# Fourth layer's attention: the other half of each head for the rotary embedding, copied by the sync engine's DMAs instead of projected a second time

## The chip, the cores and the metric

One core of one Trainium2 chip runs the whole program in one launch. Its engines work side by side, each through its own list of instructions in order: PE (TensorE, matrix products), DVE (VectorE), ACT (ScalarE), POOL (GpSimd) and SP (SyncE, which here only issues DMAs). Semaphores hold them together. The metric is the device time of the program in microseconds (us), lower is better.

## The reference, cut to what matters

A decoder of four layers works on 32 sequences of 64 tokens and 128 channels; each layer has self-attention, cross-attention and a feed-forward part. The fourth layer's self-attention has 16 heads of 64 channels, with a rotary embedding on q and k:

```python
def _rope(x, sin, cos):
    d = x.shape[-1] // 2
    x_hi, x_lo = (x[..., :d], x[..., d:])
    y_lo = x_lo * cos + x_hi * sin
    y_hi = x_hi * cos - x_lo * sin
    return jnp.concatenate([y_lo, y_hi], axis=-1)
...
proj = x @ W_in.T + b_in
...
q = _rope(q, sin, cos)
k = _rope(k, sin, cos)
att = jnp.einsum('bhqd,bhkd->bhqk', q, k) * jnp.asarray(scale, x.dtype)
...
att = jax.nn.softmax(att, axis=-1)
y = jnp.einsum('bhqk,bhkd->bhqd', att, v)
...
return y @ W_out.T + b_out
```

So each channel of a rotated head needs the projected channel itself, times a cosine, and the channel 32 places away in the same head, times a sine.

## The kernel before, in words

The fourth layer's self- and cross-attention is `program_d3`. It runs in four rounds (`g`), each over 8 sequences; a round has two streams (`s` = 0 and 1) of 4 sequences, 256 tokens each, and `take_turns` lets the two streams alternate step by step. Every engine has a `program_d3` of its own, written as a generator whose `yield`s are the steps; what an engine runs is the steps of its own generators in that fixed order. Banks of PSUM are handed over with `claim` and `fill` on PE's side and `take` and `done` on the reader's; `wait_read` waits until a reader is done with a bank.

The 16 heads are worked in two halves of 8, `heads8(0)` and `heads8(1)`, called h0 and h1 below. The steps of a half are: projection of q, projection of k, values v, scores with the softmax, transposes of the probabilities, mix with v, transposes of the mix, output. `in_step(heads8(0), heads8(1), 4)` starts h1 four steps behind h0, so that h1's projections stand among h0's transposes and mixes. Channels lie on the 128 partitions, two heads to a tile, four tiles (`c`) to a half; tokens lie along the free axis.

For the rotation PE projects each tile twice (`full`): with the weights `w3q` (or `w3k`) and with `w3qs` (`w3ks`), the same weights with the two halves of every head exchanged, prepared on the host. DVE reads both banks with one operation each, which adds the bias and multiplies by a table (sine into `t_a`, cosine into `t_b`, three slots each), and POOL adds the two into `qk3`. The signal `ready` counts these additions, 16 in a round and stream; the scores wait for the last of a half. `qk3` lies in the block region_b, the weights in the block wd, the biases in vecs and the sine and cosine tables in consts, and those are the names that a profile row shows.

## Time and profile before

| | |
|---|---|
| median of three runs | 1589.04 us (1586.34, 1589.04, 1589.16) |
| the profiled execution | 1583.29 us, of which its span 1581.5 us |
| mean granted TensorE clock, share of full speed | 0.795 |
| busy, share of the span: PE / DVE / ACT / POOL | 68% / 61% / 33% / 28% |
| chain that ended last: PE / DVE / ACT / POOL / DMA | 47% / 27% / 7% / 6% / 6% |
| the four rounds of the fourth layer's attention | about 1035 to 1458 us of the span |

The profile is one execution. Its span is the time from its first instruction to its last; the rows below it all come from that execution, while runs are compared by their medians. Rows of the timeline put several like instructions together (x8), and a product in single precision stands as two rows of PE.

### The profile page before, as it was taken

How to read it: one execution, taken by the hardware profiler on the slowest of the kernel's cores; microseconds unless marked ns; L12 is line 12 of the kernel's file. 1: busy time of each engine (PE TensorE's matmuls, PEld its weight loads, DVE VectorE, ACT ScalarE, POOL GpSimd, SP SyncE). 2: the span in 40 equal slices, each digit the busy share in tenths (PEclk: the TensorE clock that was granted, in tenths of full speed). 3: DMA queues.
4: the chain of work that ended last, by engine and by line, in shares of the span. 5: the costliest groups of instructions: out<-in, count | busy, mean ns of one | idle time of the engine just before them, and what ended most of it. 6: DMA issues, size and time to landing. Idle time of an engine off the chain costs nothing.

```text
span 1581.5 us, 27085 instructions
## 1 busy us (share of the span) xinstructions
PE 1083.3 (68%) x10287; PEld 881.9 (56%) x10287; DVE 961.1 (61%) x2664; ACT 527.6 (33%) x1141; POOL 437.1 (28%) x575
## 2 busy tenths in 40 slices
PE   4626534894878949395646358768799899898552
PEld 2515413763667626395535247657677677676451
DVE  6595877566665676323677401178697797796711
ACT  1534534461634525031202035402513315125120
POOL 2021101041431414203324130077152251341223
PEclk7656565995969969597757579979999999899676
DMA  9000100000000000273000148610000000002053
GB/s 309 14 14 1 34 1 7 2 15 1 2 12 11 8 1 1 107 235 131 25 16 19 53 161 267 204 26 17 16 2 1 8 2 8 1 1 107 11 142 88
DMA packets 66288, 82.22 MB, mean 52 GB/s; under 512 B 17705, under 2 KB 53233, under 8 KB 65905
## 3 DMA queue, kind: packets, MB, share of 16 engines
q1 hardware_dynamic: 62064, 72.09, 14.6%
q0 software_dynamic: 4096, 8.40, 1.8%
q8 instruction: 84, 1.38, 0.4%
q14 instruction: 44, 0.35, 0.1%
HBM read 65.13 MB, written 15.34 MB: 51 GB/s over the span
## 4 chain that ended last, share of the span: by engine, by line
PE 47%; DVE 27%; ACT 7%; DMA 6%; POOL 6%; issue 5%; SPq 0%; DVEq 0%; POOLq 0%; ACTq 0%
PE psum L545 38%; PE psum L549 9%; DMA region_a<-e_dram 4%; POOL sorted_dram L2439 2%; DVE stats L1455 2%; DVE region_b L2056 1%; DVE soft L1843 1%; DVE mx L1846 1%; ACT L1132 1%; POOL sorted_dram L2497 1%; ACT mT L1142 1%; POOL region_a L2501 1%; ACT region_b L1142 1%; DVE mv L1459 1%; DVE region_b L1455 1%
## 5 line engine op out<-in xcount | busy, mean ns | idle before, releaser
L545 PE MATMUL psum<-xnT,wd 128*128 128x256 f32 x568 | 149.2, 416 | 6.0 <-DVE soft L1843 4.5
L2326 POOL TENSOR_TENSOR veps<-mv,eps 128x2 f32<-128x2 f32 (+1 forms) x60 | 12.5, 208 | 432.4 <-DVE mv L1459 432.2
L545 PEld LDWEIGHTS psum<-xnT,wd 128*128 128x128 f32 x568 | 113.7, 208 | 27.5 <-DVE soft L1843 8.1
L1132 ACT ACTIVATE soft<-soft 128x512 f32<-128x512 f32 (+1 forms) x110 | 67.0, 616 | 165.0 <-POOL soft L2374 143.9
L549 PE MATMUL psum<-consts,xn 128*128 128x128 f32 x88 | 25.8, 403 | 140.2 <-DVE xn L1465 139.6
L2374 POOL TENSOR_TENSOR soft<-soft,mx 128x512 f32<-128x512 f32 x64 | 66.7, 1042 | 148.5 <-DVE mx L1846 148.5
L545 PE MATMUL psum<-region_b,region_a 128*128 128x128 f32 (+1 forms) x696 | 93.9, 294 | 17.3 <-DMA region_a<-e_dram 16.4
L2416 POOL TENSOR_TENSOR region_b<-t_a,t_b 128x256 f32<-128x256 f32 x128 | 92.2, 727 | 38.9 <-DVE t_b L2045 32.2
L545 PEld LDWEIGHTS psum<-region_b,region_a 128*128 128x128 f32 (+1 forms) x696 | 85.0, 205 | 25.3 <-DMA region_a<-e_dram 21.3
L549 PEld LDWEIGHTS psum<-consts,xn 128*128 128x128 f32 x88 | 14.9, 170 | 150.5 <-issue 139.5
L1136 ACT ACTIVATE probsT<-psum 128x512 f32<-128x512 f32 (+1 forms) x134 | 71.1, 557 | 83.1 <-PE psum L549 82.5
L549 PE MATMUL psum<-consts,soft 128*128 128x128 f32 (+1 forms) x432 | 70.2, 291 | 34.2 <-DVE soft L1660 14.9
L549 PE MATMUL psum<-consts,region_a 128*128 128x128 f32 x240 | 51.7, 339 | 58.9 <-DVE region_a L1745 24.2
L2199 DVE COPY region_b<-psum 128x128 f32<-128x128 f32 x58 | 16.9, 292 | 112.1 <-PE psum L545 112.1
L1136 ACT ACTIVATE xnT<-psum 128x256 f32<-128x256 f32 (+2 forms) x41 | 16.9, 423 | 199.7 <-PE psum L549 199.3
L549 PE MATMUL psum<-consts,region_b 128*128 128x128 f32 (+1 forms) x130 | 35.1, 338 | 62.5 <-DMA region_b<-sorted_dram 42.8
L549 PEld LDWEIGHTS psum<-consts,soft 128*128 128x128 f32 (+1 forms) x432 | 47.0, 143 | 52.4 <-issue 29.8
L549 PEld LDWEIGHTS psum<-consts,region_a 128*128 128x128 f32 x240 | 31.6, 160 | 73.5 <-issue 27.9
L2439 POOL DMA_INDIRECT sorted_dram<-region_a,mlw x48 | 47.2, 983 | 82.1 <-DVE mlw L2167 68.9
L2045 DVE SCALAR_TENSOR_TENSOR t_a<-psum,vecs,consts 128x256 f32<-128x256 f32 x128 | 61.5, 480 | 10.0 <-PE psum L545 6.3
L545 PE MATMUL psum<-wd,xnT 128*64 128x256 f32 (+5 forms) x464 | 60.1, 358 | 9.0 <-DVE xnT L1911 9.0
L1136 ACT ACTIVATE region_b<-psum 128x128 f32<-128x128 f32 (+3 forms) x94 | 37.5, 399 | 81.4 <-PE psum L549 59.8
(462 smaller groups left out, 2837.3 us busy)
## 6 DMA issues: line engine op xcount, KB each, us to landing
region_a<-e_dram SPq DMA_DIRECT2D x39, 514.0 KB, 4.6
region_a<-e_dram SPq DMA_DIRECT2D x19, 768.0 KB, 5.2
wd<-wd_dram SPq DMA_DIRECT2D x1, 4454.0 KB, 24.2
region_b<-e_dram SPq DMA_DIRECT2D x1, 4096.0 KB, 13.6
y_sorted_dram<-region_b SPq DMA_DIRECT2D x58, 64.0 KB, 4.3
region_b<-sorted_dram SPq DMA_DIRECT2D x13, 256.0 KB, 3.1
sorted_dram<-hpad SPq DMA_DIRECT2D x1, 3072.0 KB, 13.1
region_c<-sorted_dram SPq DMA_DIRECT2D x12, 256.0 KB, 3.6
```

Source lines behind the costliest of these rows:

```text
L545: return nc.tensor.matmul(o, l, r, start=start, stop=stop)
L549: return nc.tensor.transpose(o, i, ident[0:n, 0:n])
L1132: own.did(nc.scalar.activation(o, i, f, **k), sig_)
L1136: B.done(own, g, key, nc.scalar.activation(o, view(b) if view else b, f, **k))
L1142: ins = nc.scalar.activation(W.mT[:, r, :], b[:, 0:N2], ACT.Identity, scale=C["headmask"][:, r:r + 1], **({"bias": bias[:, r:r + 1]} if bi ...
L1455: own.did(V.bn_stats(W.stats[:, j, :], src[:, j, :]))
L1459: own.did(V.bn_aggr(W.mv[:, j, :], W.stats[:, j, :]), norm_sig(ph, "var") if j == W.T - 1 else None)
L2045: D_.done(own, g, (t, "p", k, c, i), V.scalar_tensor_tensor(heads(buf[:, n % 3, :], B2), heads(b[:, 0:N2], B2), C[names[i]][:, 4 * hh + c: ...
L2199: R_.done(own, 0, (name, "y", k), V.tensor_copy(slot_y[k % RING], b[:, 0:P]))
L2374: own.did(G.tensor_tensor(p, p, bc(m.unsqueeze(3), [P, 2, 4, SEQ]), ALU.subtract), stage(d, "shift", s))
L2416: own.did(G.tensor_tensor(W.qk3[:, k, c, :], W.t_a[:, n % 3, :], W.t_b[:, n % 3, :], ALU.add), stage("d3", "ready", s))
L2439: G.indirect_dma_start(sorted_dram, row[t], xn_keep[:, t, :], None).then_inc(scattered(), 16)
```

## The change

The second projection goes: `w3qs`, `w3ks` and their biases leave the weights. PE projects q and k once, two tiles to a bank (`project`). ACT moves each bank with the bias into `qk3`. SP then copies `qk3` into a second buffer, `W.turned`, with the 32-partition halves of every head exchanged: four DMAs of 32 partitions by 1024 columns (128 KB) for each of q and k, each stream and each half of the heads, 32 in a round (`turn_halves`). POOL multiplies `qk3` by the cosine in place, DVE multiplies `W.turned` by the sine in place and adds it to `qk3`; each of these operations covers all four tiles, 1024 columns. `t_a` and `t_b` become one buffer, `t_ab`, of which four slots serve as `turned` of k. The sine table's sign is exchanged on the host. `ready` now counts 4 in a round and stream. The diff, cut to its core:

```diff
-       ("w3q", 1024), ("w3qs", 1024), ("w3k", 1024), ("w3ks", 1024), ("w3v", 1024), ("w3o", 1024),
+       ("w3q", 1024), ("w3k", 1024), ("w3v", 1024), ("w3o", 1024),
...
-           "d3": {"xn": 4, "var": 2, "rstd": 2, "max": 4, "shift": 4, "exp": 8, "rowgroup": 3, "ready": 16}}
+           "d3": {"xn": 4, "var": 2, "rstd": 2, "max": 4, "shift": 4, "exp": 8, "rowgroup": 3, "ready": 4}}
...
-        t_a = sb("t_a", [P, 3, TOK])
-        t_b = sb("t_b", [P, 3, TOK])
+        t_ab = sb("t_ab", [P, 6, TOK])
+        t_a, t_b = t_ab[:, 0:3, :], t_ab[:, 3:6, :]
+        halves_turned = sb("halves_turned", [P, HALVES, 4, N2])
...
+            W.turned = [halves_turned[:, i, :, :], t_ab[:, 0:4, N]]
...
-                    for k, names in enumerate((("w3q", "w3qs"), ("w3k", "w3ks"))):
-                        for c in range(4):
-                            for i in range(2):
-                                o = P * (4 * hh + c)
-                                full(D_, g, (t, "p", k, c, i), C[names[i]][:, o:o + P], W.xnT, "dve")
-                        yield
+                    def project(k, name):
+                        for i in range(2):
+                            b = D_.claim(pe, g, (t, "p", k, i), "act")
+                            for c in range(2):
+                                o = P * (4 * hh + 2 * i + c)
+                                ins = mm(b[:, N2 * c:N2 * c + N2], C[name][:, o:o + P], W.xnT)
+                            D_.fill(g, (t, "p", k, i), ins)
+
+                    project(0, "w3q")
+                    yield
+                    project(1, "w3k")
...
-                    pe.wait_ge(QK.sem, QK.at(g, 8 * hh + 7))
+                    pe.wait_ge(QK.sem, QK.at(g, 2 * hh + 1))
...
+                    def project(k, name):
+                        if hh:
+                            D_.take(act, g, (("l3a", s, 0), "s", 1))
+                        for i in range(2):
+                            b = D_.take(act, g, (t, "p", k, i))
+                            for c in range(2):
+                                ins = nc.scalar.activation(W.qk3[:, k, 2 * i + c, :], b[:, N2 * c:N2 * c + N2], ACT.Identity,
+                                                           bias=C[name][:, 4 * hh + 2 * i + c:4 * hh + 2 * i + c + 1])
+                                if c == 0:
+                                    own.did(ins)
+                            D_.done(own, g, (t, "p", k, i), ins)
+
+                    project(0, "b3q")
+                    yield
+                    project(1, "b3k")
...
-                    for k, names in enumerate((("b3q", "b3qs"), ("b3k", "b3ks"))):
-                        for c in range(4):
-                            n = 8 * hh + 4 * k + c
-                            if n >= 3:
-                                dve.wait_ge(QK.sem, QK.at(g, n - 3))
-                            for i, (buf, table) in enumerate(((W.t_a, "sinF" if k else "sinFq"), (W.t_b, "cosF" if k else "cosFq"))):
-                                b = D_.take(dve, g, (t, "p", k, c, i))
-                                D_.done(own, g, (t, "p", k, c, i), V.scalar_tensor_tensor(
-                                    heads(buf[:, n % 3, :], B2), heads(b[:, 0:N2], B2), C[names[i]][:, 4 * hh + c:4 * hh + c + 1],
-                                    bc(C[table].unsqueeze(1), [P, B2, SEQ]), ALU.add, ALU.mult))
-                        yield
...
+                    for k, table in enumerate(("sinFq", "sinF")):
+                        wait_load(dve, ("turned", s, k), 2 * g + hh, 4)
+                        turned = W.turned[k].rearrange("p c (q t) -> p c q t", q=B2)
+                        own.did(V.tensor_tensor(turned, turned, bc(C[table].unsqueeze(1).unsqueeze(1), [P, 4, B2, SEQ]), ALU.mult))
+                    own.sync()
+                    for k in range(2):
+                        COS = sig(("d3_cos", s), 4)
+                        dve.wait_ge(COS.sem, COS.at(g, 2 * hh + k))
+                        own.did(V.tensor_tensor(W.qk3[:, k, :, :], W.qk3[:, k, :, :], W.turned[k], ALU.add), QK)
...
-                    for k in range(2):
-                        if hh and not k:
-                            D_.take(pool, g, (("l3a", s, 0), "s", 1))
-                        for c in range(4):
-                            n = 8 * hh + 4 * k + c
-                            D_.wait_read(pool, g, (t, "p", k, c, 1))
-                            own.did(G.tensor_tensor(W.qk3[:, k, c, :], W.t_a[:, n % 3, :], W.t_b[:, n % 3, :], ALU.add),
-                                    stage("d3", "ready", s))
-                        yield
+                    yield
+                    yield
+                    for k, table in enumerate(("cosFq", "cosF")):
+                        wait_load(pool, ("turned", s, k), 2 * g + hh, 4)
+                        plain = W.qk3[:, k, :, :].rearrange("p c (q t) -> p c q t", q=B2)
+                        own.did(G.tensor_tensor(plain, plain, bc(C[table].unsqueeze(1).unsqueeze(1), [P, 4, B2, SEQ]), ALU.mult),
+                                sig(("d3_cos", s), 4))
...
+            def turn_halves(g, hh, s):
+                W, t = HALF[s], ("l3a", s, hh)
+                for k in range(2):
+                    if hh:
+                        QK = stage("d3", "ready", s)
+                        sp.wait_ge(QK.sem, QK.at(g, k))
+                    for i in range(2):
+                        D_.wait_read(sp, g, (t, "p", k, i))
+                    for r in range(0, P, 32):
+                        dma(W.turned[k][r:r + 32, :, :], W.qk3[r ^ 32:(r ^ 32) + 32, k, :, :], ("turned", s, k), 4)
+
+            for g in range(GROUPS):
+                for hh in range(2):
+                    for s in range(HALVES):
+                        turn_halves(g, hh, s)
+                if g + 1 < GROUPS:
+                    for s in range(HALVES):
+                        D_.take(sp, g, (("l3x", s), "v"))
+                    load_ctxT("ctxT_d", g + 1)
...
-    t["sinF"] = np.sin(ang) * np.where(r % 64 < 32, 1, -1)[:, None]
+    t["sinF"] = np.sin(ang) * np.where(r % 64 < 32, -1, 1)[:, None]
```

Where it moves instructions is shown at three places. On DVE, the first half of a round, h0, before: after the layer norm's last operation stand 32 rotation operations (the first and last two are shown), the v additions of both streams, and then the softmax.

```order
L2045 SCALAR_TENSOR_TENSOR t_a<-psum,vecs,consts 128x256
L2045 SCALAR_TENSOR_TENSOR t_b<-psum,vecs,consts 128x256
...
L2045 SCALAR_TENSOR_TENSOR t_a<-psum,vecs,consts 128x256
L2045 SCALAR_TENSOR_TENSOR t_b<-psum,vecs,consts 128x256
L2056 TENSOR_TENSOR region_b<-psum,vecs 64x8x64 x8
L1843 TENSOR_TENSOR soft<-psum,consts 128x8x64
L1846 TENSOR_REDUCE mx<-soft 128x8
```

On DVE, the same place after the change:

```order
L1854 TENSOR_TENSOR xg<-xg,vecs 128x256
L2070 TENSOR_TENSOR region_b<-psum,vecs 64x8x64 x4
L2079 TENSOR_TENSOR halves_turned<-halves_turned,consts 128x1024
L2079 TENSOR_TENSOR t_ab<-t_ab,consts 128x4x256
L2084 TENSOR_TENSOR region_b<-region_b,halves_turned 128x4x256
L2084 TENSOR_TENSOR region_b<-region_b,t_ab 128x4x256
L2070 TENSOR_TENSOR region_b<-psum,vecs 64x8x64 x4
L2079 TENSOR_TENSOR halves_turned<-halves_turned,consts 128x1024
L2079 TENSOR_TENSOR t_ab<-t_ab,consts 128x4x256
L2084 TENSOR_TENSOR region_b<-region_b,halves_turned 128x4x256
L2084 TENSOR_TENSOR region_b<-region_b,t_ab 128x4x256
L1866 TENSOR_TENSOR soft<-psum,consts 128x8x64
```

The rotation has become eight operations of 1024 columns, four for each stream, and they have moved from ahead of the v additions to behind them, ahead of the first softmax operation (the L1866 row, L1843 before).

On DVE, the second half, h1, before: the rows from the last rotation operation ahead of the row sums (rs) of h0 up to the v additions of h1.

```order
L2045 SCALAR_TENSOR_TENSOR t_b<-psum,vecs,consts 128x256
L2069 TENSOR_REDUCE rs<-soft 128x8 x2
L2071 RECIPROCAL rs<-rs 128x16
L2045 SCALAR_TENSOR_TENSOR t_a<-psum,vecs,consts 128x256
...
L2045 SCALAR_TENSOR_TENSOR t_b<-psum,vecs,consts 128x256
L2076 TENSOR_TENSOR region_c<-psum,rs 128x512 x2
L2056 TENSOR_TENSOR region_b<-psum,vecs 64x8x64 x8
L1843 TENSOR_TENSOR soft<-psum,consts 128x8x64
```

The same place after the change, from the last softmax operation of h0 on:

```order
L1869 TENSOR_REDUCE mx<-soft 128x8
L2092 TENSOR_REDUCE rs<-soft 128x8 x2
L2094 RECIPROCAL rs<-rs 128x16
L2092 TENSOR_REDUCE rs<-soft 128x8 x2
L2094 RECIPROCAL rs<-rs 128x16
L2099 TENSOR_TENSOR region_c<-psum,rs 128x512 x4
L2070 TENSOR_TENSOR region_b<-psum,vecs 64x8x64 x4
L2079 TENSOR_TENSOR halves_turned<-halves_turned,consts 128x1024
L2079 TENSOR_TENSOR t_ab<-t_ab,consts 128x4x256
L2084 TENSOR_TENSOR region_b<-region_b,halves_turned 128x4x256
L2084 TENSOR_TENSOR region_b<-region_b,t_ab 128x4x256
```

In before the rotation operations of h1, 32 of them in four blocks of eight, stood between h0's softmax, row sums and output scaling (region_c<-psum,rs); now nothing stands between these, and the eight operations of h1's rotation stand behind the scaling and the v additions of h1.

On PE, from the first projection of a round to the first mix (region_b,probsT), before, where the fourth row is the first projection of h1:

```order
L545 MATMUL psum<-xnT,wd 128x256 x32
L545 MATMUL psum<-wd,xnT 64x256 x16
L545 MATMUL psum<-region_b 64x64 x64
L545 MATMUL psum<-xnT,wd 128x256 x8
L549 MATMUL psum<-consts,soft 128x128 x8
L545 MATMUL psum<-xnT,wd 128x256 x8
L549 MATMUL psum<-consts,soft 128x128 x8
L545 MATMUL psum<-xnT,wd 128x256 x8
L545 MATMUL psum<-region_b,probsT 64x128 x16
```

and after:

```order
L547 MATMUL psum<-xnT,wd 128x256 x16
L547 MATMUL psum<-wd,xnT 64x256 x16
L547 MATMUL psum<-region_b 64x64 x64
L547 MATMUL psum<-xnT,wd 128x256 x4
L551 MATMUL psum<-consts,soft 128x128 x8
L547 MATMUL psum<-xnT,wd 128x256 x4
L551 MATMUL psum<-consts,soft 128x128 x8
L547 MATMUL psum<-xnT,wd 128x256 x4
L547 MATMUL psum<-region_b,probsT 64x128 x16
```

The order is the same; the blocks of products with xnT as the first operand have half their length, and the scores (64x64) of both streams stand ahead of all of h1's projections in both.

## Rows read from the trace of the kernel before

**Rows 1.** Windows: the third round of the fourth layer's attention; columns in the first line.

```profile
core 0: us, PE busy (x) PEld busy (x) DVE busy (x) ACT busy (x) POOL busy (x), PEclk, DMA share, GB/s
...
1249.25:1355.33 106.08, 94.82 (x988) 75.98 (x988) 84.79 (x183) 32.37 (x62) 35.07 (x48) 0.94 0.01 4
```

**Rows 2.** Windows: the start of the projections in that round, same columns.

```profile
1253.00:1258.00 5.00, 5.00 (x15) 4.12 (x15) 2.70 (x6) 0.39 (x1) 1.22 (x2) 0.57 0.00 0
```

**Rows 3.** Timeline of PE, third round: start, duration, operation, [idle before, releaser].

```profile
1251.57 0.66 PE L549 MATMUL psum<-consts,xn 128*128 128x128 f32 x2 [5.43 <-DVE xn L1465]
...
1253.29 15.97 PE L545 MATMUL psum<-xnT,wd 128*128 128x256 f32 x64
1269.19 3.67 PE L545 MATMUL psum<-wd,xnT 128*64 128x256 f32 x32
1272.79 3.43 PE L545 MATMUL psum<-region_b 64*64 64x64 f32 x128
...
1281.90 1.09 PE L549 MATMUL psum<-consts,soft 128*128 128x128 f32 x8 [0.41 <-DVE t_a L2045]
1282.83 3.62 PE L545 MATMUL psum<-xnT,wd 128*128 128x256 f32 x16
...
1291.37 1.97 PE L545 MATMUL psum<-region_b,probsT 128*64 128x128 f32 x32 [0.19 <-DVE t_a L2045]
```

**Rows 4.** Timeline of DVE, third round.

```profile
1270.32 5.73 DVE L2056 TENSOR_TENSOR region_b<-psum,vecs 64x512 f32<-64x512 f32 x8 [0.51 <-PE psum L545]
1276.08 0.69 DVE L1843 TENSOR_TENSOR soft<-psum,consts 128x512 f32<-128x512 f32 x1
...
1281.37 0.47 DVE L2045 SCALAR_TENSOR_TENSOR t_a<-psum,vecs,consts 128x256 f32<-128x256 f32 x1
...
1284.50 1.27 DVE L2069 TENSOR_REDUCE rs<-soft 128x8 f32<-128x512 f32 x2
...
1298.30 1.32 DVE L2076 TENSOR_TENSOR region_c<-psum,rs 128x512 f32<-128x512 f32 x2
1299.79 5.75 DVE L2056 TENSOR_TENSOR region_b<-psum,vecs 64x512 f32<-64x512 f32 x8 [0.17 <-PE psum L545]
1305.66 0.69 DVE L1843 TENSOR_TENSOR soft<-psum,consts 128x512 f32<-128x512 f32 x1
...
1309.55 0.69 DVE L1843 TENSOR_TENSOR soft<-psum,consts 128x512 f32<-128x512 f32 x1 [0.74 <-PE psum L545]
```

**Rows 5.** Groups by form: busy us, mean ns of one | idle before.

```profile
L1639 DVE TENSOR_TENSOR t_b<-consts,mlw 128x1024 f32<-128x1024 f32 x2 | 2.4, 1224 | 0.1
...
L2416 POOL TENSOR_TENSOR region_b<-t_a,t_b 128x256 f32<-128x256 f32 x128 | 92.2, 727 | 38.9 <-DVE t_b L2045 32.2
L2374 POOL TENSOR_TENSOR soft<-soft,mx 128x512 f32<-128x512 f32 x64 | 66.7, 1042 | 148.5 <-DVE mx L1846 148.5
...
L1136 ACT ACTIVATE region_b<-psum,vecs 128x256 f32<-128x256 f32 x4 | 2.3, 564 | 1.1 <-PE psum L549 1.1
```

**Rows 6.** Timeline of ACT, third round.

```profile
1279.97 0.63 ACT L1132 ACTIVATE soft<-soft 128x512 f32<-128x512 f32 x1 [0.69 <-POOL soft L2374]
```

**Rows 7.** Timeline of SP's queue at the program's start.

```profile
0.75 0.40 SPq L2507 DMA_DIRECT2D consts<-consts_dram  x1
...
8.20 7.64 SPq L2507 DMA_DIRECT2D region_b<-ctx_v_dram  x8
```

**Rows 8.** DMA issues: count, KB each, median us from issue to landing.

```profile
y_sorted_dram<-region_b SPq DMA_DIRECT2D x58, 64.0 KB, 4.3
...
out_dram<-x_all SPq DMA_DIRECT2D x4, 256.0 KB, 2.4
```

**Rows 9.** Timeline of all engines near 240 us, second layer.

```profile
239.25 2.12 DVE L1776 TENSOR_SCALAR region_b<-region_b,gm 88x2048 f32<-88x2048 f32 x1
239.69 0.60 POOL L2471 MEMSET region_a<- 128x528 f32 x1
...
248.22 1.28 DVE L1776 TENSOR_SCALAR region_b<-region_b,gm 88x2048 f32<-88x2048 f32 x1
```

More of the change, by code:

```diff
@@ L2409, in heads8 @@
                     t = ("l3a", s, hh)
-                    for k in range(2):
-                        if hh and not k:
-                            D_.take(pool, g, (("l3a", s, 0), "s", 1))
-                        for c in range(4):
-                            n = 8 * hh + 4 * k + c
-                            D_.wait_read(pool, g, (t, "p", k, c, 1))
-                            own.did(G.tensor_tensor(W.qk3[:, k, c, :], W.t_a[:, n % 3, :], W.t_b[:, n % 3, :], ALU.add),
-                                    stage("d3", "ready", s))
-                        yield
+                    yield
+                    yield
+                    for k, table in enumerate(("cosFq", "cosF")):
[3 more added lines that the diff above has]
+                                sig(("d3_cos", s), 4))
                     yield
@@ L2607, in _ @@
             experts("m2", SLOT_TILES2, EXP2, io["e2"])
-            for g in range(1, GROUPS):
-                for s in range(HALVES):
-                    D_.take(sp, g - 1, (("l3x", s), "v"))
-                load_ctxT("ctxT_d", g)
+            def turn_halves(g, hh, s):
[16 more added lines that the diff above has]
+                    load_ctxT("ctxT_d", g + 1)
             D_.take(sp, GROUPS - 1, (("l3a", HALVES - 1, 1), "o", T2 - 1))
@@ L2708, in per_query_head @@
         return np.repeat(w.reshape(D, 4, 1, 8), 4, axis=2).reshape(D, D)
-    def swap_halves(w):
-        return w.reshape((16, 2, 32) + w.shape[1:])[:, ::-1].reshape(w.shape)
     def tokens(v):
@@ L2731 @@
           "cent": a["L2_ffn_centroids"].T,
-          "w3q": wq3.T, "w3qs": swap_halves(wq3).T, "w3k": wk3.T, "w3ks": swap_halves(wk3).T,
+          "w3q": wq3.T, "w3k": wk3.T,
           "w3v": parity(np.ascontiguousarray(wv3.T), 64),
@@ L2740 @@
             "ln2b": col(a["L1_ffn_ln2_b"]), "conv": a["L1_ffn_conv_w"].reshape(D, 3),
-            "b3q": col(bq3, 8), "b3qs": col(swap_halves(bq3), 8), "b3k": col(bk3, 8), "b3ks": col(swap_halves(bk3), 8),
+            "b3q": col(bq3, 8), "b3k": col(bk3, 8),
             "b3xq": col(a["L3_xattn_b_q"]), "b3xk": col(a["L3_xattn_b_k"]), "b0v": row(b0[2 * D:]),
```

2 rows, old and new, of the table VECS are left out of this document.

## The prediction, made before the changed kernel ran

> **What bounds the kernel now.** The chain that ended last names PE first and DVE second, but over the whole program, and the change touches only the fourth layer's self-attention, which runs in four rounds of about 106 us. So the windows by round come first: the third, from 1249.25, is 106.08 us, with PE busy 94.82, DVE 84.79, ACT 32.37 and POOL 35.07 [rows 1]. PE looks like the bound, but a cut in PE work counts only where PE's work ends last, so I went through this round in order of time on PE and DVE.
>
> First half of the heads (h0). PE starts the 64 rows of projection at 1253.29 (each product is two rows) and needs 15.97 us; the first 15 rows take 5.00 us, at a granted clock of 0.57 (close to the lower level of 1.2 GHz), behind 5.43 us in which PE stood idle before 1251.57 [rows 2, 3]. DVE follows product by product, then adds the biases of v from 1270.32 for 5.73 us and starts the softmax at 1276.08 [rows 4]. So h0 is bound by PE.
>
> Second half (h1). From 1276.08 to 1299.79, when its v additions begin, DVE has no idle time worth naming, and it is at the softmax of h1 at 1305.66 [rows 4]. Its 23.7 us are 5.3 of softmax steps (to 1281.37), 32 rotation operations 0.39 apart (eight lie between 1281.37 and 1284.50 [rows 4]; 12.5 in all), 3.1 of row sums with their reciprocals and 2.6 of output scaling (two rows of 1.32 at most [rows 4]). PE meanwhile has only small gaps, all released by DVE [rows 3]. So h1 is bound by DVE.
>
> **What leaves and what comes, per round.** PE loses half of 128 projection rows. DVE loses 64 fused bias-times-table operations (0.47 each, 0.39 apart [rows 4]: 25.0 us) and gets 16 operations over 128x1024 with both inputs in SBUF: a sine product and an addition for q and k, two streams, two halves. Before has that price directly: 1.224 us for a 128x1024 product of two SBUF inputs [rows 5], so 19.6 us. DVE's total falls by 5.4 us. But all 16 now stand behind the v additions and ahead of the scores, as the order on DVE shows, and nothing on DVE can fill the time in which they are waited for. So the total decides nothing; the place does.
>
> **h0.** At 1258.0, 15 projection rows are done. The other 49 took 11.19 us, 0.228 each; 17 remain instead: 3.9, so PE reaches v at 1261.9 instead of 1269.19. In before DVE could begin v 1.13 after that point, which gives 1263.0. Now DVE works down its list: v of stream 0 (half of 5.73, 2.87), its rotation 4 x 1.224 = 4.9, the same for stream 1, with gaps 15.7 in all: softmax at 1278.7 instead of 1276.08. **+2.6.**
>
> **h1.** Scores of stream 1 can start only with its rotation, at 1278.7. Behind them PE has, in its order, the projection of q for stream 0, transposes, q of stream 1, transposes, k, mix, k, mix, v. The first transposes need the exponentials of both softmax steps of stream 0; in before the second of these ends at 1280.60, 4.5 behind the softmax start [rows 6], so now at about 1283.3, later than PE's own 1278.7 + 1.7 (half of 3.43) + 1.8 (half of 3.62) = 1282.2. From 1283.3: transposes 1.09 twice, projections 1.81 three times, mix 1.97 [rows 3] twice, but the scaling of the last mix (1.32 [rows 4]) stands on DVE ahead of v: 1283.3 + 2.2 + 5.4 + 3.9 + 1.3 and the hand-overs = 1296.4. Then 15.7 of v additions and rotation: 1312.1 against 1305.66. **+6.4 so far** (this contains the +2.6). The DVE work in that stretch, 11.0 of 17.7 us, leaves some 6.7 us idle: the rotation operations that used to fill it are gone.
>
> Two corrections. PE stands idle about 6 us ahead of the scores of stream 1, as it did 5.43 before 1251.57, and the stretch behind that made 15 rows cost 5.00 instead of 3.42 [rows 2]: up to 1.9 over the scores and first projection, of which the wait for the exponentials hides 1.1: +0.8. Behind the softmax of h1, PE now has the first half's output done, so the 0.74 that DVE waits at 1309.55 [rows 4] goes: -0.7. **+6.5 a round.** Bounds: +3.5 if the wait for exponentials and the scaling hide and the tail gains 1.2; +8.3 with 1.9 for the clock.
>
> **Hidden edits.** ACT's 16 evacuations per half with bias: 0.564 by the nearest row [rows 5], 9.0 us in h0 from about 1255, so k of stream 1 is out at 1264, and its copies have until 1274.9. SP's copies, 32 per round of 128 KB: none between two places of SBUF is in the trace. Issue: 7.64 for eight gives 0.96 each at most and 0.40 at least [rows 7], landing 2.4 to 4.3 [rows 8]. For k of stream 0 in h0: evacuated at 1261.8, four issues 1.6 (at 0.4) to 3.8, landing 2.4 to 4.3: 1265.8 to 1269.9, wanted by DVE at 1267.1. That is 1.3 in hand or 2.8 late. In h1 over 3 us are in hand. I take zero; the bound is +2.7 a round. Behind these copies on SP stands only the next round's context load.
>
> **POOL beside DVE.** POOL multiplies qk3 by cosine in 128x1024. Price: a line through 0.727 at 256 columns and 1.042 at 512 [rows 5] gives 1.67; doubling 1.042 gives 2.08; four times 0.727 is 2.91. I take 1.9, nearest the 512-column row. POOL is not the bound (35 of 106 us), but the products of k of stream 0 and of both of stream 1 fall beside stream 0's rotation on DVE in h0, and one does in h1: 4 a round. Does that slow DVE? One pair of rows speaks to it: the same product of 88x2048 took 1.28 with POOL idle, and 2.12 when it started at 239.25 beside memsets that ran to 240.29 [rows 9]: 0.84 over the usual 1.28, 80% of the 1.04 us of overlap. That is an engine that was kept out, not one that was slowed a little. In the attention rounds before, DVE and POOL overlap for long without either lengthening (0.727 is POOL's mean over 128 [rows 5], 0.47 DVE's [rows 4]), but there DVE's first input comes from PSUM; no row has a two-SBUF-input operation beside a long POOL operation. So bounds 0 and 4 x 2.91 x 0.8 = 9.3; I take 4 x 1.9 x 0.8 = **+6.1 a round**, all on DVE's list, which is the path there.
>
> The Trainium skill (SBUF — State Buffer, section Who interferes with whom) says that a vector tensor_tensor with both inputs in SBUF contends with a GpSimd operation that reads SBUF, and that the second of the two is blocked entirely until the first ends; with at most one SBUF input it does not contend. The rows agree with both halves as far as they go (2.12 beside memsets, 0.47 with an input from PSUM); by the rule the sum has the +6.1, without it not.
>
> **Sum.** 4 x (6.5 + 6.1) = +50.4. The profiled execution took 1583.29 (span 1581.5 and 1.8 around it); the median of the runs is 1589.04, 5.75 above. 1583.3 + 50.4 = 1633.7, at the median 1639.
>
> **Rivals.**
> 1. DVE and POOL run side by side: 4 x 6.5 = +26, 1615 (1603 to 1622). For it: the undisturbed rows of the rounds. Against: the 2.12 row.
> 2. Copies between SBUF halves are late: each uses 32 partitions at both ends, a form that the trace lacks. Decisive once a copy takes over 1.3 longer than I assume; at the bound 4 x 2.7 = +11 on top of the forecast, 1650; with landings of 8 us +6 a round, 1663.
> 3. Faster: DVE's removed work counts after all, by covering the wait in h1. The point is the 6.7 us of idle time ahead of 1296.4: if PE reaches v there without it, softmax of h1 comes at 1305.4, and with the tail -1 a round, 1585. If in-place additions of 1024 columns also run at the 88x2048 rate (1.28 [rows 9], so 0.64 for 1024) instead of 1.224, 16 x 0.58 = 9.3 a round go: against +6.5 that is -2.8 a round, 1578. Against: the 1.224 row is the same shape and type, and PE's chain in h1 has no slack.
> 4. No change within 0.2% (about 3 us, what a measurement of this kernel can tell from none): the same two in part.
>
> **How the numbers follow.** Forecast (blocked DVE) 0.52, its own range 1626 to 1650; rival 1 0.28; rival 2 0.08; faster 0.08; same 0.04. Leaving out 0.2: low 1604 takes in nearly all of rival 1, high 1664 the late copies. Faster 0.08, same 0.04, slower 0.88.
>
> **What would show it.** Right: the projection rows of h0 at 32 and v about 7 us earlier; DVE's 128x1024 operations at 1.22, except those beside a POOL product, which read about 1.5 longer; softmax of h0 2.6 to 7 later and an idle stretch of DVE of some 6 us ahead of h1's v additions; rounds of 117 to 119 us. Wrong: if those operations read 1.22 throughout, rival 1; if DVE or POOL waits for copies, rival 2; if rounds are under 106 us, rival 3.

## The result, and the profile after

The changed kernel takes 1650.52 us (median of four runs, 1648.99 to 1653.37) against 1589.1 us of before: a ratio of 1.0404, 95% interval 1.038 to 1.0428 (the two medians alone give 1.0387). It is slower by 61 us, 15 a round. The forecast was 1639, slower, by DVE and POOL keeping each other out.

The third round again, now 122.60 us where it was 106.08 [rows 1], in the windows of the profile after (length, then busy time and count of PE, PEld, DVE, ACT and POOL, granted clock, DMA share, GB/s):

```profile
1286.28:1408.88 122.60, 86.05 (x924) 70.32 (x924) 88.04 (x135) 44.94 (x94) 35.39 (x24) 0.83 0.16 38
```

PE has lost 8.8 us of work and the round has grown by 16.5: the work that left was not the work that ended last. PE in order of time (start, duration, operation, idle before and its releaser):

```profile
1288.95 0.66 PE L551 MATMUL psum<-consts,xn 128*128 128x128 f32 x2 [5.44 <-DVE xn L1488]
...
1290.67 8.54 PE L547 MATMUL psum<-xnT,wd 128*128 128x256 f32 x32
1299.15 3.67 PE L547 MATMUL psum<-wd,xnT 128*64 128x256 f32 x32
1314.44 3.32 PE L547 MATMUL psum<-region_b 64*64 64x64 f32 x64 [11.62 <-DVE region_b L2084]
1322.11 3.32 PE L547 MATMUL psum<-region_b 64*64 64x64 f32 x64 [4.34 <-DVE region_b L2084]
1325.36 3.17 PE L547 MATMUL psum<-xnT,wd 128*128 128x256 f32 x8
```

The projections have 32 rows, and v starts 8.48 us behind their start, 15.90 in before [rows 3]. Then PE waits 11.62 and 4.34 us for DVE's additions into `qk3`. A row of the scores behind these waits takes about twice as long as in before (3.32 us for 64 rows, 3.43 for 128 [rows 3]), a row of the projection 1.75 times as long (3.17 for 8, 3.62 for 16 [rows 3]). DVE in the same stretch:

```profile
1300.35 2.85 DVE L2070 TENSOR_TENSOR region_b<-psum,vecs 64x512 f32<-64x512 f32 x4 [9.56 <-PE psum L547]
1303.23 1.22 DVE L2079 TENSOR_TENSOR halves_turned<-halves_turned,consts 128x1024 f32<-128x1024 f32 x1
1304.37 3.36 DVE L2079 TENSOR_TENSOR t_ab<-t_ab,consts 128x1024 f32<-128x1024 f32 x1
1307.77 3.25 DVE L2084 TENSOR_TENSOR region_b<-region_b,halves_turned 128x1024 f32<-128x1024 f32 x1
1310.94 3.36 DVE L2084 TENSOR_TENSOR region_b<-region_b,t_ab 128x1024 f32<-128x1024 f32 x1
1314.33 2.85 DVE L2070 TENSOR_TENSOR region_b<-psum,vecs 64x512 f32<-64x512 f32 x4
1317.21 1.23 DVE L2079 TENSOR_TENSOR halves_turned<-halves_turned,consts 128x1024 f32<-128x1024 f32 x1
...
1321.99 0.69 DVE L1866 TENSOR_TENSOR soft<-psum,consts 128x512 f32<-128x512 f32 x1
...
1340.36 2.85 DVE L2070 TENSOR_TENSOR region_b<-psum,vecs 64x512 f32<-64x512 f32 x4 [0.17 <-PE psum L547]
1343.24 1.63 DVE L2079 TENSOR_TENSOR halves_turned<-halves_turned,consts 128x1024 f32<-128x1024 f32 x1
1344.80 3.37 DVE L2079 TENSOR_TENSOR t_ab<-t_ab,consts 128x1024 f32<-128x1024 f32 x1
1348.19 3.25 DVE L2084 TENSOR_TENSOR region_b<-region_b,halves_turned 128x1024 f32<-128x1024 f32 x1
...
1360.27 0.69 DVE L1866 TENSOR_TENSOR soft<-psum,consts 128x512 f32<-128x512 f32 x1
```

DVE stands idle 9.56 us, works its list, and three of the four 1024-column operations of stream 0 take 3.25 to 3.36 us; the same line on stream 1 takes 1.23. In h1, behind the v additions that begin at 1340.36, two more are long, and the one ahead of them a little (1.63). The softmax of h0 comes 31.3 us behind the first projection (22.8 in before [rows 3, 4]), that of h1 69.6 behind it (52.4). What lies beside the long ones is on POOL:

```profile
1300.80 2.37 POOL L2438 TENSOR_TENSOR region_b<-region_b,consts 128x1024 f32<-128x1024 f32 x1 [11.18 <-DMA halves_turned<-region_b]
1303.40 9.81 POOL L2438 TENSOR_TENSOR region_b<-region_b,consts 128x1024 f32<-128x1024 f32 x3 [0.22 <-DMA t_ab<-region_b]
...
1341.42 8.94 POOL L2438 TENSOR_TENSOR region_b<-region_b,consts 128x1024 f32<-128x1024 f32 x3 [3.97 <-DMA t_ab<-region_b]
```

Its product alone takes 2.37, also while DVE adds v from PSUM beside it; the three that began at 1303.40 take 9.81, 3.27 each. In h1 too three products come in one block, as POOL, which multiplies in place, waits 3.97 us for the copy of k. DVE's operation of 1303.23 was already running when POOL's began at 1303.40 and reads 1.22: the one that starts first runs through, and from there the two engines take turns here. By groups (busy us, mean ns of one):

```profile
L2079 DVE TENSOR_TENSOR t_ab<-t_ab,consts 128x1024 f32<-128x1024 f32 x16 | 36.6, 2289 | 0.0
...
L2084 DVE TENSOR_TENSOR region_b<-region_b,halves_turned 128x1024 f32<-128x1024 f32 x16 | 31.7, 1982 | 0.5
L2079 DVE TENSOR_TENSOR halves_turned<-halves_turned,consts 128x1024 f32<-128x1024 f32 x16 | 27.2, 1702 | 0.5
...
L2084 DVE TENSOR_TENSOR region_b<-region_b,t_ab 128x1024 f32<-128x1024 f32 x16 | 23.7, 1483 | 0.0
```

```profile
L2438 POOL TENSOR_TENSOR region_b<-region_b,consts 128x1024 f32<-128x1024 f32 x32 | 89.1, 2796 | 70.3 <-DMA halves_turned<-region_b 53.2 <-DMA t_ab<-region_b 17.1
```

These 64 DVE operations sum to 119.2 us; at the 1.224 of [rows 5] they would be 78.3. So 41 us, 10.2 a round, were spent waiting for POOL: 22 operations are longer than 1.3 us, five or six a round (the expectation of the first experiment counts 24).

SP's issues in that round, and the copies' landing (KB each, median us from issue):

```profile
1294.98 3.88 SPq L2528 DMA_DIRECT2D halves_turned<-region_b  x4
1298.97 2.53 SPq L2528 DMA_DIRECT2D t_ab<-region_b  x4
...
1330.68 2.52 SPq L2528 DMA_DIRECT2D halves_turned<-region_b  x4
1335.54 2.52 SPq L2528 DMA_DIRECT2D t_ab<-region_b  x4
```

```profile
halves_turned<-region_b SPq DMA_DIRECT2D x64, 128.0 KB, 2.4
t_ab<-region_b SPq DMA_DIRECT2D x64, 128.0 KB, 2.4
```

A copy of 128 KB is issued in 0.63 us mostly and 0.97 at most in these rows, and lands in 2.4, the lower of the bounds that were taken from [rows 7, 8].

### The profile page after: what moved, and what is told of

The parts are those of the page before. It is cut to its first block, busy times and chain, and to the rows that moved or that the text cites. A ratio compares the mean times of both kernels' runs of the same rounds, so it can differ in the third digit from the quotient of the medians.

```text
span 1651.6 us, 26500 instructions
## 1 busy us (share of the span) xinstructions
PE 1062.2 (64%) x10031; PEld 869.2 (53%) x10031; DVE 972.8 (59%) x2472; ACT 577.2 (35%) x1269; POOL 435.6 (26%) x479
## 4 chain that ended last, share of the span: by engine, by line
PE 44%; DVE 31%; ACT 7%; POOL 6%; issue 6%; DMA 5%; SPq 0%; DVEq 0%; POOLq 0%; ACTq 0%
PE psum L547 36%; PE psum L551 9%; DMA region_a<-e_dram 3%; DVE region_b L2084 3%; DVE t_ab L2079 2%; DVE region_b L2070 2%; POOL sorted_dram L2460 2%; DVE stats L1478 2%; DVE halves_turned L2079 2%; ACT L1140 1%; ACT t_ab L1166 1%; DVE soft L1866 1%; POOL sorted_dram L2518 1%; DVE mx L1869 1%; ACT mT L1150 1%
## 5 line engine op out<-in xcount | busy, mean ns | idle before, releaser
L547 PE MATMUL psum<-region_b 64*64 64x64 f32 (+4 forms) x1312 | 72.0, 297 | 96.1 <-DVE region_b L2084 95.7
L547 PEld LDWEIGHTS psum<-region_b 64*64 64x64 f32 (+3 forms) x1312 | 62.3, 194 | 103.7 <-issue 101.8
L2438 POOL TENSOR_TENSOR region_b<-region_b,consts 128x1024 f32<-128x1024 f32 x32 | 89.1, 2796 | 70.3 <-DMA halves_turned<-region_b 53.2
L547 PE MATMUL psum<-xnT,wd 128*128 128x256 f32 x312 | 94.7, 456 | 0.0
L547 PEld LDWEIGHTS psum<-xnT,wd 128*128 128x128 f32 x312 | 68.9, 233 | 12.7 <-issue 0.7
L547 PE MATMUL psum<-mT,t_ab 128*64 128x256 f32 (+1 forms) x576 | 66.2, 372 | 4.5 <-ACT qT L1166 2.1
L2070 DVE TENSOR_TENSOR region_b<-psum,vecs 64x512 f32<-64x512 f32 x64 | 44.1, 689 | 41.8 <-PE psum L547 40.0
```

The lines of the kernel that those rows point to most:

```text
L547: return nc.tensor.matmul(o, l, r, start=start, stop=stop)
L2070: ins = V.tensor_tensor(W.vbd3[r, 2 * i:2 * i + 2, :, e, :], b[r, :].rearrange("p (s q d) -> p s q d", s=2, q=4), bc(bias.unsqueeze(1), [6 ...
L2438: own.did(G.tensor_tensor(plain, plain, bc(C[table].unsqueeze(1).unsqueeze(1), [P, 4, B2, SEQ]), ALU.mult), sig(("d3_cos", s), 4))
```

## The experiments

Theory A: POOL's product and DVE's operations with two inputs in SBUF keep each other out, 41 us; the rest, some 20 us, is the place of the rotation on DVE's list. Rivals: the copies (late, or slowing SBUF), or operations of 1024 columns that are long by themselves.

**Without POOL's product.** POOL's `tensor_tensor` and DVE's wait for it are removed, so that the scores lack the cosine:

```diff
-                        own.did(G.tensor_tensor(plain, plain, bc(C[table].unsqueeze(1).unsqueeze(1), [P, 4, B2, SEQ]), ALU.mult),
-                                sig(("d3_cos", s), 4))
...
-                        dve.wait_ge(COS.sem, COS.at(g, 2 * hh + k))
```

> POOL's cosine product is left out (and DVE's wait for it), so the scores use the unmultiplied projection plus the sine part; projections, copies, sine products and additions stay. In the changed kernel's trace 24 of the 64 DVE operations over 128x1024 take 1.6 to 3.4 us and the other 40 take 1.22, the sum being 119.3 against 78.3 us. Theory (POOL and DVE keep each other out): all 64 read 1.22, and as they stand on the path the time falls by 41 us, to about 1610. Rival (the copies: the operations are long because the DMAs write and read SBUF beside them, or the copies are late): the long ones stay, the time stays at 1640 to 1651. What is then left over the 1589 of before, about 21 us, is the price of the place of the rotation on DVE.

Measured: 1613.55 us, ratio to before 1.0174 (1.0112 to 1.0236). All 64 read 1.22:

```profile
L2082 DVE TENSOR_TENSOR region_b<-region_b,halves_turned 128x1024 f32<-128x1024 f32 x16 | 19.6, 1225 | 0.5
L2079 DVE TENSOR_TENSOR t_ab<-t_ab,consts 128x1024 f32<-128x1024 f32 x16 | 19.5, 1219 | 0.0
```

The copies ran as before beside them (2.4 us to landing), so it is not the copies, and operations of 1024 columns are not long by themselves.

**The product on DVE.** POOL's product and DVE's wait for it go, and DVE multiplies by the cosine itself:

```diff
                         own.did(V.tensor_tensor(turned, turned, bc(C[table].unsqueeze(1).unsqueeze(1), [P, 4, B2, SEQ]), ALU.mult))
+                        plain = W.qk3[:, k, :, :].rearrange("p c (q t) -> p c q t", q=B2)
+                        own.did(V.tensor_tensor(plain, plain, bc(C[table.replace("sin", "cos")].unsqueeze(1).unsqueeze(1), [P, 4, B2, SEQ]), ALU.mult))
```

> The cosine product moves from POOL to DVE, in place, behind each sine product: 96 DVE operations of 128x1024 instead of 64, none on POOL. Theory: all read 1.22; 32 x 1.22 = 39 us come onto DVE's list and 41 us of waiting go, so the time stays at about 1648 (1640 to 1655). Rival (POOL is not what makes them long): 39 us on top of 1650, 1690.

Measured: 1647.15 us, ratio 1.039 (1.0334 to 1.0446). All 96 operations read 1.22. Half as many operations again on DVE cost nothing against the changed kernel: what they add (32 at 1.22, 39 us), the waiting had cost (41 us).

**POOL's product early, in a buffer of its own.** POOL no longer waits for the copies, but only for ACT's evacuations, and its products stand two steps earlier on its list:

```diff
-                        wait_load(pool, ("turned", s, k), 2 * g + hh, 4)
+                        for i in range(2):
+                            D_.wait_read(pool, g, (t, "p", k, i))
...
-                        own.did(G.tensor_tensor(plain, plain, bc(C[table].unsqueeze(1).unsqueeze(1), [P, 4, B2, SEQ]), ALU.mult),
+                        own.did(G.tensor_tensor(times_cos, plain, bc(C[table].unsqueeze(1).unsqueeze(1), [P, 4, B2, SEQ]), ALU.mult),
                                 sig(("d3_cos", s), 4))
...
-                        own.did(V.tensor_tensor(W.qk3[:, k, :, :], W.qk3[:, k, :, :], W.turned[k], ALU.add), QK)
+                        own.did(V.tensor_tensor(W.qk3[:, k, :, :], W.cos3[:, k, :, :], W.turned[k], ALU.add), QK)
```

> POOL writes its cosine product into a buffer of its own instead of in place, so it need not wait for the copies and starts as soon as ACT has evacuated a projection; DVE adds that buffer to the turned one. Same operations on every engine. Theory: POOL is done, or nearly, when DVE begins its rotation; of about 5 long operations a round 0 to 2 stay; the time falls by 25 to 40 us, to 1610 to 1625. Rival (lateness of copies): no change, 1650, as DVE still needs the copies at the same time.

Measured: 1615.34 us, ratio 1.0191 (1.0136 to 1.0246), with the whole computation. POOL, in that kernel's third round and over all, and the one DVE group that still has long members (four of 64 operations):

```profile
1274.49 9.31 POOL L2439 TENSOR_TENSOR region_a<-region_b,consts 128x1024 f32<-128x1024 f32 x4 [5.25 <-ACT region_b L1367]
```

```profile
L2439 POOL TENSOR_TENSOR region_a<-region_b,consts 128x1024 f32<-128x1024 f32 x32 | 75.1, 2364 | 28.6 <-ACT region_b L1367 28.2
```

```profile
L2081 DVE TENSOR_TENSOR halves_turned<-halves_turned,consts 128x1024 f32<-128x1024 f32 x16 | 25.3, 1580 | 0.5
```

In that round POOL's four products of h0 are done before DVE's rotation begins at 1282.66, but for the last, which ends at 1283.80; POOL's mean is 2.36.

**A memset in the product's place.** POOL waits and signals as before, and DVE waits for that signal, but the cosine is left out:

```diff
-                        own.did(G.tensor_tensor(plain, plain, bc(C[table].unsqueeze(1).unsqueeze(1), [P, 4, B2, SEQ]), ALU.mult),
-                                sig(("d3_cos", s), 4))
+                        own.sync()
+                        own.did(G.memset(W.cos3[:, :, :, :], 0.0), sig(("d3_cos", s), 4))
```

> POOL's cosine product is replaced by a memset of 128x2048 into an unused buffer at the same place and with the same waits and signals (so the cosine is left out of the result): POOL is busy about as long beside DVE but writes SBUF only. If only POOL operations that read SBUF keep DVE's two-input operations out, all of these read 1.22 and the time is that of the kernel without the product, about 1610. If any POOL operation that holds SBUF keeps DVE out, as the memset beside the 88x2048 product in the second layer (2.12 against 1.28), they read up to 3.3 and the time stays at about 1640 to 1650.

Measured: 1614.49 us, ratio 1.0188 (1.0132 to 1.0244). None of the 64 is long, though POOL writes 1.81 us at a time beside them, and though DVE still waits for POOL's signal:

```profile
L2440 POOL MEMSET region_a<- 128x2048 f32 x32 | 57.8, 1806 | 85.3 <-DMA halves_turned<-region_b 58.5 <-DMA t_ab<-region_b 26.7
```

```profile
L2086 DVE TENSOR_TENSOR region_b<-region_b,halves_turned 128x1024 f32<-128x1024 f32 x16 | 19.6, 1225 | 0.5
L2081 DVE TENSOR_TENSOR t_ab<-t_ab,consts 128x1024 f32<-128x1024 f32 x16 | 19.5, 1219 | 0.0
```

So among the two operations tried it takes the one that reads SBUF. The Trainium skill (SBUF — State Buffer, section Who interferes with whom) says just that of a vector operation with two inputs in SBUF, and that the second to start waits for the whole of the first; this run and the 3.36 beside the 1.22 agree. The same section lists tensor_scalar among the operations that can use both ports; that would make the 2.12 of [rows 9], beside a memset, another case than this one, which no run here tests.

**The rest: place or amount.** On top of the kernel without POOL's product, DVE's sine products go, so that the scores lack both tables:

```diff
-                        own.did(V.tensor_tensor(turned, turned, bc(C[table].unsqueeze(1).unsqueeze(1), [P, 4, B2, SEQ]), ALU.mult))
-                    own.sync()
```

> On top of the kernel without the cosine product, DVE's sine products are left out too (it still waits for the copies and adds them), so 32 of its 64 operations over 128x1024 go, at 1.22 each, and nothing else on any engine changes. Theory (what is left of the loss is the place: the rotation ends DVE's list ahead of the scores in both halves, so each operation there costs its full length): 39 us less than 1614, 1575. Rival (the rest is PE's chain or the copies, DVE's operations lie partly beside it): less than half of it, 1595 to 1614.

Measured: 1572.93 us, ratio 0.9895 (0.9856 to 0.9934): 32 operations of 1.22 us, 39 us, took 41 us of time by the medians (the ratios say 44). Each operation there costs its full length, as far as these runs can tell.

**The copies.** On top of the same kernel, three rounds without copies, in which DVE waits for ACT alone and works on what the first round left:

```diff
-                for hh in range(2):
+                for hh in range(2 if g == 0 else 0):
```

> On top of the kernel without the cosine product, the copies run in the first round only; in the other three DVE waits for ACT's evacuations alone and works on what lies in the second buffer. Theory (copies hidden behind the v additions): the same 1614 within 4 us. Rival (late copies cost up to 2.7 us a round): 8 us less, 1606, or more.

Measured: 1610.85 us, ratio 1.015 (1.011 to 1.019) against 1.0174 (1.0112 to 1.0236): no difference that these runs can tell, though by their intervals alone one of 10 us could hide in them. The trace of the kernel without POOL's product settles it: DVE stands idle 0.5 us in all ahead of its 16 products on `halves_turned`. At this place the copies are hidden.

**Filling the wait in the first half.** On top of the kernel with the product early:

```diff
+                    if hh:
+                        add_values()
                     for k, table in enumerate(("sinFq", "sinF")):
...
+                    if not hh:
+                        add_values()
                     for odd in range(2):
                         soft_step(own, g, (t, "s", odd), s, odd, step3(W, odd), causal2, W)
```

> On top of the kernel with the cosine product early (1615), in the first half alone DVE's v additions of a stream move from ahead of its rotation to ahead of its softmax step. DVE's amount of work is the same; the scores of stream 1 can start about 5.7 us earlier on PE. Theory (place, not amount): v additions then lie in the time in which DVE would wait for the scores, softmax of stream 0 comes 2.9 us earlier, the transposes of stream 1 2.6 us earlier: 10 us less in four rounds, about 1605. Rival (the wait ahead of the v additions of the second half is set by something else, as the copies): no change.

Measured: 1617.42 us, ratio 1.0172 (1.0128 to 1.0215): no gain. In its third round the softmax of h0 comes 25.86 us behind the first projection (25.82 in the kernel with the product early), that of h1 60.80 (60.37). DVE's rotation in that round begins so:

```profile
1284.59 2.80 DVE L2085 TENSOR_TENSOR halves_turned<-halves_turned,consts 128x1024 f32<-128x1024 f32 x1 [9.81 <-DMA halves_turned<-region_b]
1287.32 3.36 DVE L2085 TENSOR_TENSOR t_ab<-t_ab,consts 128x1024 f32<-128x1024 f32 x1
```

DVE waits for the copies now, and starts its list 9.93 us behind the first projection; with the v additions first it started at 9.49. The v additions of stream 1, 2.85 us, no longer stand ahead of the first softmax, but the rotation now meets POOL's products: the two operations shown are 3.7 us longer than 1.22 each, where the kernel below has one that is 1.0 longer (8 of 64 are long, there 4). That takes back the gain.

**PE kept busy while it waits.** On top of the kernel with the product early:

```diff
-                    pe.wait_ge(QK.sem, QK.at(g, 2 * hh + 1))
                     for odd in range(2):
                         b = D_.claim(pe, g, (t, "s", odd), "dve")
+                        if odd == 0:
+                            for n in range((12, 5 * (1 - s))[hh]):
+                                mm(b[:, 0:N2], C["w3q"][:, 0:P], W.xnT)
+                            pe.wait_ge(QK.sem, QK.at(g, 2 * hh + 1))
```

> On top of the kernel with the cosine product early (1615), PE runs extra products (12 for each stream in the first half, 5 for stream 0 in the second) into the bank of the scores while it waits for the rotation; the scores overwrite them. In that kernel's trace the scores of stream 1 took 3.32 us and the projection behind them 3.78, about twice of what they take at full clock (1.7 and 1.9), and in the second half output and scores 3.78 and 3.32. Theory (part of the rest is PE at its lower clock behind the idle time that the rotation's place makes): these go back to 1.7 to 2.0 and the time falls by 2.4 to 5 us a round, to 1595 to 1606. Rival (they hide behind DVE): within 4 us of 1615.

Measured: 1605.79 us, ratio 1.0104 (1.0063 to 1.0146), 9.6 us less by the medians (the ratios say 14, and their intervals, 1.0136 to 1.0246 and this one, just overlap), the least of what was expected, with more work on PE. In the second to fourth rounds the softmax of h1 comes 32.05 us behind that of h0, in the kernel with the product early 33.7 to 34.9. The scores of stream 1 and the projection behind them, in the kernel below and then in this one:

```profile
1296.23 3.32 PE L549 MATMUL psum<-region_b 64*64 64x64 f32 x64 [4.35 <-DVE region_b L2086]
1299.48 3.78 PE L549 MATMUL psum<-xnT,wd 128*128 128x256 f32 x8
```

```profile
1299.72 1.91 PE L549 MATMUL psum<-region_b 64*64 64x64 f32 x64 [0.38 <-DVE region_b L2089]
1301.56 1.99 PE L549 MATMUL psum<-xnT,wd 128*128 128x256 f32 x8
```

The windows of these stretches, with the granted clock third from the end:

```profile
1296.23:1303.05 6.82, 6.82 (x73) 5.88 (x73) 6.55 (x11) 2.30 (x4) 4.17 (x4) 0.50 0.01 2
```

```profile
1299.72:1303.50 3.78, 3.78 (x72) 3.20 (x72) 3.68 (x6) 0.64 (x2) 2.09 (x2) 1.00 0.02 4
```

Behind 4.35 us of idle time PE needed 3.32 and 3.78 for the two, at a granted clock of 0.50 (1.2 GHz), kept busy 1.91 and 1.99 at 1.00 (2.4 GHz). The mean granted clock of the span was 0.765 in the one and 0.784 in the other.

**Filling the wait in the second half.** On top of that kernel, q is rotated ahead of the output scaling, with POOL's product of k held back, and not held back:

```diff
+                    yield
+                    if hh:
+                        rotate((0,))
+                    yield
...
+                    rotate((1,) if hh else (0, 1))
...
+                            if s == 0:
+                                D_.wait_read(pool, g, (("l3a", HALVES - 1, 0), "o", T2 - 1))
+                            else:
+                                pool.wait_ge(stage("d3", "ready", 0).sem, stage("d3", "ready", 0).at(g, 3))
```

The last four lines are in the first of the two alone.

> On top of the kernel with the cosine product early and PE kept busy (1606): in the second half alone DVE rotates q of each stream ahead of that stream's output scaling, in the time in which it waited for PE (2.4 and 2.3 us a round there), SP copies q of both streams before k, and POOL holds back its cosine products of k until DVE works on its v additions, which read PSUM. Amount of work as before. Theory (place): the second half ends up to 3.9 us a round earlier, 15 us in all, about 1591, and DVE's 1024-column operations of the second half read 1.22. Rival (nothing to gain there, PE's chain or the copies set the end): within 4 us of 1606.

> The same without holding POOL back: it multiplies k by the cosine as soon as ACT has evacuated it, which now falls beside DVE's rotation of q. Theory (POOL and DVE keep each other out): two or more operations a round in the second half read 2.4 to 3.4 again and take 2.1 us each back, so that the time is 8 to 17 us above the kernel that holds POOL back, 1599 to 1608. Rival (no exclusion): the same time as that one.

Measured: 1615.47 us (1606.22 to 1627.08), ratio 1.0161 (1.0096 to 1.0227), and 1627.29 us, ratio 1.0247 (1.0176 to 1.0319). The first missed its expectation of 1591: nothing was gained on the kernel below (1605.79, whose interval overlaps with this one), and in the third round the softmax of h1 comes 32.85 us behind that of h0, 32.05 there. All its long operations are in h0, as expected. But DVE now waits for the copy, on DVE and on SP:

```profile
1318.42 1.23 DVE L2071 TENSOR_TENSOR halves_turned<-halves_turned,consts 128x1024 f32<-128x1024 f32 x1 [6.06 <-DMA halves_turned<-region_b]
```

```profile
1312.23 5.45 SPq L2546 DMA_DIRECT2D halves_turned<-region_b  x8
```

From the first issue at 1312.23 to DVE's start at 1318.42 lie 6.2 us, and DVE waits 6.06. In all three kernels that rotate earlier, these two and the one with v later, DVE waits for copies: they are hidden only as long as the rotation is late. The second kernel has 12 long operations in place of 4, the eight more 13 us longer in all, and is 12 us slower than the first, as theory A has it, though the two intervals overlap.

No version with the whole computation beat the kernel before: the nearest is the one with PE kept busy, 1605.79.

## Why the prediction was right, and which of its terms were off

The mechanism and its place were right: DVE's list ends both halves, its 1024-column operations stand there, and those beside POOL's product wait for it. By steps:

- **h0's start.** Said: DVE at v 7.3 us earlier. Measured: 9.68 us behind the first projection instead of 17.03 [rows 3, 4], 7.35.
- **Price of the operations.** Said: 1.224, those beside POOL some 1.5 longer. Measured: 1.22 where undisturbed, and up to 2.1 longer.
- **The place, without POOL.** Said: +6.5 a round, +26. Measured without POOL's product: 1613.55 against 1586.03 on the same chip, +27.5. By parts, in the second and third rounds of that kernel (means, against before): h0 +2.8 (said +2.6), h1 +4.9 (said +3.8, and +0.8 for the clock), the stretch behind the softmax of h1 -0.8 (said -0.7; the two rounds are +1.0 and -2.7). Within h1 the split was off: keeping PE busy gave some 2.4 a round back, against 0.8 for the clock, so that by estimate 2.5 is left for PE's chain, against 3.8. These two errors nearly cancel, and so far the close +6.5 is luck.
- **The term that was mis-sized: DVE and POOL.** Said: 4 operations a round, 1.9 us of POOL each, 80% of it lost, +6.1 a round. Measured: 5.5 a round, 2.36 us of POOL each, 1.9 lost per operation on average (79%, as said) and 2.1 at most, 10.2 a round on DVE's list; in time the changed kernel and the one without the product differ by 0.023 of 1589 us, 36.5 or 9.1 a round. POOL's price lay between the 1.9 that was taken and the 2.91 that was its bound. The count was right in h0, three, and wrong in h1: two or three instead of one, because the product in place waits for the copy of k there and POOL's last two or three then come beside DVE's rotation.
- **The row that it was read from.** The 2.12 of [rows 9] was taken as the sign that POOL keeps DVE out. It is a memset beside a tensor_scalar with one tensor input, and a memset does not keep these operations out. So the row was no evidence for the exclusion that was forecast, and that it agrees with the rule of the Trainium skill, as the prediction says, is wrong: the rule is of two SBUF inputs and of a GpSimd operation that reads. The row led to the right cause by a case that does not carry over, which is luck; the rule itself carried.
- **Copies.** Said: hidden, landing 2.4 to 4.3. Measured: 2.4, and no difference without them, for DVE at this place. That POOL's product also waits for them was left out of the sum.
- **Rivals.** Side by side (1615) is what the runs without the exclusion show: 1613.55 to 1615.34. That DVE's smaller total would count after all needs a place where it can: with 32 operations less at the present place the kernel is 1572.93, below before, so the amount counts in full once it stands on the path, and what was removed in h1 was replaced by idle time.

1650.5 lies 11 us above the forecast, within its range; 9.1 to 10.2 instead of 6.1 a round is that difference. Of the signs that were named, the idle stretch ahead of h1's v additions came out (4.06 and 2.26 us, said some 6); three were undershot: the round is 122.6 us (said 117 to 119), the softmax of h0 8.5 us later (said 2.6 to 7), the long operations 2.1 longer (said 1.5).

## What to carry to other kernels

When work is moved to another engine to relieve one, ask first what stands last on each engine's list: here DVE lost 25 us a round of spread operations that filled its waits and got 19.6 in one block ahead of the scores, and that was 27 us slower before any interference. Do not put a POOL operation that reads SBUF beside DVE operations with two SBUF inputs: start it when DVE works from PSUM or waits, where POOL's product read 2.37 and DVE's v additions 2.85, as in the kernel before (5.73 for both streams [rows 4]); moving POOL's product ahead gave back 35 of 61 us with the same work. A gap that such a block makes on PE can be paid a second time in PE's clock behind it: 4.35 us of idle time here, then 6.8 us at a granted clock of 0.50.

## What the runs showed of the hardware

- Two-input operations of 128x1024 on DVE: 1.22 us alone, 3.36 when they wait for a POOL product of 2.36; with both queued they alternate one by one in the changed kernel, and POOL's product reads 3.27. Not always: in the first round of the kernel with the product early, POOL ran two products in a row (4.64 us from 1052.63) while one DVE operation waited, which read 4.60; what decides this is not shown:

```profile
1053.77 4.60 DVE L2081 TENSOR_TENSOR halves_turned<-halves_turned,consts 128x1024 f32<-128x1024 f32 x1
```

- A POOL memset of 1.81 us beside them lengthens none of 64.
- A POOL product of 128x1024 takes 2.36 us, more than the 1.67 of the line through 256 and 512 columns [rows 5].
- ACT evacuates 128x256 with a bias in 0.49 us on average where such evacuations follow each other, 0.564 in [rows 5]:

```profile
L1365 ACT ACTIVATE region_b<-psum,vecs 128x256 f32<-128x256 f32 x128 | 52.6, 490 | 15.6 <-PE psum L547 14.9
```
